# One transformer layer on 8 cores: stacks of high and low parts moved from TensorE to DMA, weights loaded and split in pieces

## The chip, the cores and the metric

The kernel runs on the 8 cores of one Trainium2 chip. Each core works alone on its own share of the batch (4 of 32 sequences); nothing passes between cores. The metric is the device time in microseconds (us) of the slowest core. Each core has five engines with instruction queues of their own: TensorE (PE in the rows; its weight loads are PEld), VectorE (DVE), ScalarE (ACT), GpSimd (POOL) and SyncE (SP, which issues every DMA of this kernel). Each queue runs in order; a wait on a semaphore holds everything behind it on the same engine.

## The reference

One pre-norm layer over x of shape (32, 256, 128): attention with 16 heads of 8 and relative position tables, then a mixture of 8 experts, each token taking its best two.

```python
def _L0_attn_ref(x, W_qkv, b_qkv, W_out, b_out, rel_emb_k, rel_emb_v):
    idx = jnp.arange(s)
    dist = jnp.clip(idx[None, :] - idx[:, None], -R, R) + R      # R = 64
    pe_k, pe_v = rel_emb_k[dist], rel_emb_v[dist]
    qkv = (x @ W_qkv + b_qkv).reshape(b, s, 3, H, hd)
    ...
    score = jnp.einsum('bhqd,bhkd->bhqk', q, k) + jnp.einsum('bhqd,qkd->bhqk', q, pe_k)
    attn = jax.nn.softmax(score, axis=-1)
    ctx = jnp.einsum('bhqk,bhkd->bhqd', attn, v) + jnp.einsum('bhqk,qkd->bhqd', attn, pe_v)
    ...
    return ctx @ W_out + b_out

def _L0_ffn_ref(x, gate_kernel, w0_kernel, w1_kernel, wo_kernel):
    gate_logits = jnp.einsum('ble,en->bln', x, gate_kernel)
    top_k_weights, top_k_indices = jax.lax.top_k(gate_logits, TOP_K)
    ...
    layer_mult = jax.nn.silu(layer_w0) * layer_w1
    intermediate = jnp.einsum('blnh,nhe->blne', layer_mult, wo_kernel)
    return jnp.einsum('blne,bln->ble', intermediate, weights)

x = x + _L0_attn_ref(_layernorm(x), ...)
x = x + _L0_ffn_ref(_layernorm(x), ...)
```

## The kernel before

The program is one list of time slots. Slots 0 to 63 are attention: a core has 4 sequences (b = 0 to 3), each sequence has two units of 8 heads (u = 2b, 2b + 1), and each unit has 8 slots, one for every 32 queries (n = 0 to 7), so slot = 8u + n and a sequence takes 16 slots. From slot 27 on (FFN_SLOT) every slot also holds one or two halves of an expert's hidden layer (`hidden`, `output`); after slot 63 only these are left. All five engines walk through the same slots, each in its own order.

What a slot does in attention. PE computes the scores (`scores`: lines 507 and 516), DVE the negated row maximum (line 954, tile nmax), ACT the exponentials (line 801, tile prob). SP stores the probabilities near the diagonal to DRAM (`store_p`, line 290) and, in every even slot s, loads those of slots s - 2 and s - 1 back in skewed order (`load_prel`, line 300, four DMAs, tile prel), after a wait for the landing of both stores. Four slots later than the scores (LT = LB = 4) PE transposes the loaded band (`band_transposes`, line 541) and then the probabilities (`transposes`, line 528); ACT copies the second out (line 809), ACT or DVE the first; POOL masks some of them (`mask_far`, line 375); every fourth slot PE multiplies with the values (`context`, lines 565 to 571). So the load issued in slot s is needed by PE in slot s + 2, behind the scores of that slot and ahead of those of the next.

Preparation of a sequence and what follows on its attention are placed by two tables in half slots. PRE counts from the first slot of the sequence: sums, the norm, transposes, the projection of q and k (PROJECT, `take_qk` on DVE), then HI_LO: ACT rounds q and k to fp32r (`hi_parts`, line 736) and DVE takes what is left (`lo_parts`, line 890). POST counts from four slots after its last one: context rows, the output projection (OUT_PROJ, with `residual` on DVE and `rstd_2` on POOL), then XS: DVE normalises (`normalise_2`, line 986, tile cn) and PE transposes the result (line 687), ACT copies it, and so on to the gate.

The stacks. Scores need, for every group g of 4 heads, a tile qk[:, b % 2, g, w, :] whose 128 rows are the four products of parts: for q (w = 0) high, high, low, low, for k (w = 1) high, low, high, low. Before, PE builds it: `stack` (lines 459 and 460) multiplies 32 rows of qk_hi and qk_lo by a selection matrix `sel` into a PSUM bank, four matmuls for each of 16 stacks, and ACT copies the bank out (`take_stack`, line 742). The rows are ordered head by head (32 rows a head). POOL then spreads each stack to the tile a2 (`build_a2`, line 361, 128x1024). For the first two stacks ACT and DVE read the PSUM bank themselves at the start (lines 748, 750, 945, 948). The two stacks of a unit are placed at STACK0, STACK1 and STACK2, STACK3 of PRE, that is in slots 16b - 5, 16b - 4, 16b and 16b + 2; the first unit's two stand ahead of slot 0.

The experts' weights. w0, w1 and wo are 1 MB each and are loaded once, each by one DMA: LOAD_SLOT gives slots 2, 9 and 20, and slot 1 for the x of the third and fourth sequence. w0 and w1 land in the tile ffn, which the experts use from slot 27 on, and POOL splits each in two instructions of 128x2048 in slots 5 and 12 (lines 422 and 424).

The program before the loop has its own order: the first projection goes to a bank of its own, DVE builds masks and tables in between.

Of the kernel before, what the change touches and what calls it, by code (L numbers as in the profile page):

```python
# [87 lines left out]
def layer_program(nc, x, w_qkv, small, sel_in, ek_win, pick_in, w0, w1, wo, out):  # L88
    ctx = ExitStack()
    with ctx:  # L90
# [176 lines left out]
        def _(sp):  # L267
            sp.dma_start(resid[:, 0, :, :], x_v[0]).then_inc(s_x[0], 16)
# [34 lines left out]
            for slot in range(SLOTS + 1):  # L303
                if slot < UH * NU:
                    store_p(slot)
                t = slot - 1
                if 0 <= t < UH * NU and t % 2 == 1:
                    load_prel(t // UH, t % UH - 1)
                if slot in LOAD_SLOT[0:2]:
                    i = LOAD_SLOT.index(slot)  # L310
                    if i == 1:
                        sp.wait_ge(s_part, 2)
                    sp.dma_start(stage.rearrange("p (n h) -> p n h", n=NE),
                                 (w0, w1)[i].rearrange("n e h -> e n h")).then_inc(s_stage, 16)
                if slot == LOAD_SLOT[3]:
                    for b in range(2, NB):
                        sp.dma_start(resid[:, b, :, :], x_v[b]).then_inc(s_x[b], 16)
                if slot == LOAD_SLOT[2]:
                    sp.dma_start(wo_sb[:, :, :, :], wo.rearrange("n (m p) e -> p n m e", p=P)).then_inc(s_wo_in, 16)
# [7 lines left out]
        def _(gp_):  # L327
# [27 lines left out]
            def build_a2(u, g2):  # L355
                b, half = divmod(u, UB)
                g = 2 * half + g2
                gp_.wait_ge(s_stk[g], b + 1)
                if u >= 2:
                    gp_.wait_ge(s_s, UH * (u - 1))  # L360
                gp_.tensor_tensor(a2[:, u % 2, g2, :, :],  # L361
                                  qk[:, b % 2, g, 0, :].bitcast(F32).unsqueeze(2).to_broadcast([P, S, GH]),
                                  head4[:, :].unsqueeze(1).to_broadcast([P, S, GH]), ALU.mult).then_inc(s_a2, 1)

            def mask_far(t):
# [7 lines left out]
                if t == 2:  # L373
# [815 lines left out]
```

## Time and profile before

| | us |
|---|---|
| median of 3 runs (slowest core) | 306.58 (303.36 to 306.96) |
| profiled execution, slowest core | 308.22 |
| its span from first to last instruction, core 2 | 306.4 |
| spans of the eight cores | 294.6 to 306.4 |
| PE busy | 258.1 (84%) |
| DVE busy | 178.1 (58%) |
| ACT busy | 144.6 (47%) |
| POOL busy | 79.3 (26%) |
| DMA on SP's queue | 22.84 MB, 31.5% of 16 DMA engines |

A share of busy time is an average over a start, an attention stretch, a stretch with experts in it, and an end; which engine is waited for has to be read for each. The page's second part has a digit for each fortieth of the span (7.7 us): the busy share in tenths, for PEclk the clock granted to PE in tenths of its full 2.4 GHz (5 is 1.2 GHz). In a timeline row the bracket at the end says how long the engine sat idle before it, and for what.

### The profile page before, as it was taken

The numbers are of one execution on the slowest core, as the hardware profiler recorded it, in microseconds if no ns is written. First come the engines' busy times: TensorE is split into PE (matmuls) and PEld (weight loads), VectorE is DVE, ScalarE is ACT, GpSimd is POOL, SyncE is SP. The second block draws the span as 40 slices with busy tenths as digits, with TensorE's granted clock in tenths as the row PEclk, the third lists the DMA queues.
The fourth block names the chain that finished last, engine by engine and source line by source line (L and its number), as shares of the span: only waits on it lengthen the run. The fifth ranks groups of instructions, "written<-read, shape, count | busy, mean of one in ns | idle before, by whom it ended". The sixth has DMA issues, their size and how long they took to land.

```text
span 306.4 us, 8830 instructions; the slowest of 8 cores (294.6 to 306.4 us)
## 1 busy us (share of the span) xinstructions
PE 258.1 (84%) x3470; PEld 219.2 (72%) x3470; DVE 178.1 (58%) x422; ACT 144.6 (47%) x321; POOL 79.3 (26%) x89
## 2 busy tenths in 40 slices
PE   6586467982996739999999599999998999898894
PEld 2364356762774627888889498898887788888894
DVE  3976325469265525583565537645675654549884
ACT  2335324451463424766656436666575755422220
POOL 3534470179131200632312003432120021000000
PEclk9859859596799957999999859999999999999999
DMA  6206744552223641333333212352333333100000
GB/s 137 71 16 122 182 97 73 147 148 52 63 64 103 179 97 42 96 84 67 84 79 75 57 38 65 78 109 68 87 74 71 81 86 94 28 0 2 18 2 17
DMA packets 42472, 23.39 MB, mean 76 GB/s; under 512 B 8512, under 2 KB 41664, under 8 KB 42432
## 3 DMA queue, kind: packets, MB, share of 16 engines
q1 hardware_dynamic: 42432, 22.84, 31.5%
q8 instruction: 28, 0.46, 0.7%
q14 instruction: 12, 0.10, 0.1%
HBM read 13.19 MB, written 9.63 MB: 74 GB/s over the span
## 4 chain that ended last, share of the span: by engine, by line
PE 65%; DMA 12%; DVE 9%; issue 6%; SPq 4%; ACT 3%; POOL 0%; DVEq 0%; ACTq 0%; POOLq 0%
PE o_b L606 10%; PE pt_b L528 7%; DMA pscr<-prob 6%; PE s_b L516 6%; PE rt_b L565 5%; PE h_b L592 5%; DMA prel<-pscr 5%; PE rt_b L541 4%; PE s_b L507 4%; PE h_b L594 4%; PE h_b L593 4%; SPq L300 3%; DVE nmax L954 2%; PE rt_b L568 2%; ACT prob L801 2%
## 5 line engine op out<-in xcount | busy, mean ns | idle before, releaser
L954 DVE TENSOR_REDUCE nmax<-s_b 128x2 f32<-128x512 f32 x51 | 35.2, 690 | 55.4 <-PE s_b L516 55.3
L801 ACT ACTIVATE prob<-s_b,nmax 128x256 f32<-128x256 f32 x102 | 42.8, 470 | 39.6 <-DVE nmax L954 39.6
L375 POOL TENSOR_TENSOR pm<-pT,tri 128x256 f32<-128x256 f32 x32 | 23.4, 732 | 128.4 <-ACT pT L809 103.7
L809 ACT ACTIVATE pT<-pt_b 128x512 f32<-128x512 f32 x64 | 38.3, 599 | 27.2 <-PE pt_b L528 25.3
L528 PE MATMUL pt_b<-small_sb,prob 128*128 128x128 f32 x256 | 42.7, 294 | 0.0
L541 PE MATMUL rt_b<-small_sb,prel 128*128 128x128 f32 x128 | 27.2, 297 | 16.4 <-DMA prel<-pscr 14.7
L606 PE MATMUL o_b<-wo_sb,ffn 128*128 128x128 f32 x256 | 35.0, 281 | 3.5 <-DVE resid L1046 3.4
L361 POOL TENSOR_TENSOR a<-qk,head 128x1024 fp32r<-128x1024 f32 x14 | 26.7, 1907 | 40.4 <-ACT qk L742 40.4
L606 PEld LDWEIGHTS o_b<-wo_sb,ffn 128*128 128x128 f32 x256 | 32.1, 196 | 4.5 <-DVE ffn L1035 3.7
L528 PEld LDWEIGHTS pt_b<-small_sb,prob 128*128 128x128 f32 x256 | 33.6, 154 | 0.1
L592 PE MATMUL h_b<-xw_hi,w_hi 128*128 128x256 f32 x100 | 32.4, 324 | 0.0
L541 PEld LDWEIGHTS rt_b<-small_sb,prel 128*128 128x128 f32 x128 | 16.6, 152 | 19.1 <-issue 13.6
L507 PE MATMUL s_b<-qk,a 128*128 128x256 f32 x102 | 26.6, 345 | 3.6 <-DVE qk L948 3.0
L594 PE MATMUL h_b<-xw_hi,w_lo 128*128 128x256 f32 x100 | 28.7, 287 | 0.0
L817 ACT ACTIVATE rT<-rt_b 128x256 f32<-128x256 f32 x41 | 15.8, 384 | 27.4 <-PE rt_b L541 27.3
L593 PE MATMUL h_b<-xw_lo,w_hi 128*128 128x256 f32 x100 | 28.6, 286 | 0.0
L516 PE MATMUL s_b<-ek,a 64*32 64x72 f32 (+15 forms) x816 | 24.8, 301 | 0.0
L565 PE MATMUL rt_b<-pT,val 128*32 128x128 f32 x512 | 21.8, 290 | 2.3 <-issue 1.3
L592 PEld LDWEIGHTS h_b<-xw_hi,w_hi 128*128 128x128 f32 x100 | 19.4, 194 | 2.2 <-issue 0.7
L507 PEld LDWEIGHTS s_b<-qk,a 128*128 128x128 f32 x102 | 17.0, 210 | 4.9 <-issue 3.3
L832 ACT ACTIVATE ffn<-h_b 128x512 f32<-128x512 f32 x25 | 15.0, 599 | 11.2 <-PE h_b L594 11.2
L1046 DVE SCALAR_TENSOR_TENSOR resid<-o_b,wf,resid 128x128 f32<-128x128 f32 x64 | 19.3, 343 | 1.3 <-PE o_b L606 1.3
(155 smaller groups left out, 488.7 us busy)
## 6 DMA issues: line engine op xcount, KB each, us to landing
prel<-pscr SPq DMA_DIRECT2D x128, 64.0 KB, 2.3
pscr<-prob SPq DMA_DIRECT2D x32, 160.0 KB, 2.3
pscr<-prob SPq DMA_DIRECT2D x16, 128.0 KB, 1.8
ffn<-w SPq DMA_DIRECT2D x2, 1024.0 KB, 8.7
pscr<-prob SPq DMA_DIRECT2D x16, 96.0 KB, 1.8
resid<-x SPq DMA_DIRECT2D x4, 128.0 KB, 4.1
out<-resid SPq DMA_DIRECT2D x4, 128.0 KB, 1.9
small_sb<-small SPq DMA_DIRECT2D x1, 397.0 KB, 6.2
```

The costliest lines, as they stand in the source:

```text
L507: mm(o[:, g2, 0:S], a2[:, u % 2, g2, QS * n:QS * n + QS, :].rearrange("p q h -> p (q h)"), qk[:, b % 2, 2 * half + g2, 1, :], start=True, ...
L516: last = mm(o[32 * i:32 * i + 32, g2, k0:k0 + width], a1[rows, u % 2, oct_, :, :].rearrange("p q h -> p (q h)"), ek[rows, c, j0:j0 + width ...
L528: last = tr(PT[:, S * g2 + P * kc:S * g2 + P * kc + P], prob[:, v % 2, n, g2, P * kc:P * kc + P], ident)
L541: last = tr(RT[:, P * g2:P * g2 + P], prel[:, n, g2, :], ident)
L565: mm(o_of(g2, m), val[:, b % 2, kc, UH * half + GH * g2 + m, :], pT[:, k, :, g2, kc, m, :], start=(kc == 0), stop=False)
L592: mm(o_m, w01_hi[:, i, e, cols], xw_hi[:, b % 2, :], start=True, stop=False)
L593: mm(o_m, w01_hi[:, i, e, cols], xw_lo[:, b % 2, :], start=False, stop=False)
L594: last = mm(o_m, w01_lo[:, i, e, cols], xw_hi[:, b % 2, :], start=False, stop=True)
L606: last = mm(OB[:, D * c:D * c + D], act_of[j % RING][:, S * m + P * c:S * m + P * c + P], wo_sb[:, e, m, :], start=(m == 0), stop=(m == NM ...
L801: f(prob[:, u % 2, n, g2, :], logits(slot)[:, g2, 0:S], ACT.Exp, bias=nmax[:, slot % 2, g2:g2 + 1], scale=1.0).then_inc(s_exp, 1)
L809: f(pT[:, hu % 2, hp, :, :, :, :].rearrange("p x c h q -> p (x c) h q"), PT[:, :].rearrange("p (a q h) -> p a h q", a=NG * NC, h=GH), ACT. ...
L954: V.tensor_reduce(nmax[:, slot % 2, :], logits(slot)[:, :, 0:S], AX.X, ALU.max, negate=True).then_inc(s_mx, 1)
```

## The change

1. Stacks: `stack` leaves PE and ACT. SP copies the rows inside SBUF with six DMAs a stack, and the 128 rows are now ordered by part (32 rows of the four heads for each of the four products). `sel`, its load of 256 KB and its cast are gone; head4 is built for the new order. Everyone who waited for s_stk now waits for 96 (six DMAs by 16). The first a2 tiles are built from SBUF.
2. `build_a2` on POOL is in four pieces of 128x256.
3. w0, w1 and wo are loaded in eight pieces of 128 KB, one in a slot (W_SLOT: from slots 2, 10 and 18 on), each behind the slot's other DMAs; POOL splits each piece two slots later. The x of the third and fourth sequence are loaded in slots 5 and 9.
4. `normalise_2` has its own place NORM_2, one half slot ahead of XS. HI_LO is divided: HI (ACT) one half slot later, LO (DVE) two.

```diff
-PRE = {"SUMS": -42, "NORM": -36, "ROWS_T": -31, "PROJECT": -16, "HI_LO": -14, "STACK0": -10, "STACK1": -8,
+PRE = {"SUMS": -42, "NORM": -36, "ROWS_T": -31, "PROJECT": -16, "HI": -13, "LO": -12, "STACK0": -10, "STACK1": -8,
-POST = {"CX0": -6, "CX1": 2, "CN_T": 4, "OUT_PROJ": 6, "XS": 10, "GATE": 12, "GE": 14, "GATE_SUM": 15, "WEIGHTS": 16}
+POST = {"CX0": -6, "CX1": 2, "CN_T": 4, "OUT_PROJ": 6, "NORM_2": 9, "XS": 10, "GATE": 12, "GE": 14, "GATE_SUM": 15, "WEIGHTS": 16}
-LOAD_SLOT = (2, 9, 20, 1)
+W_SLOT = (2, 10, 18)
+X_SLOT = (5, 9)
...
+            def stack(b, g):
+                sp.wait_ge(s_hi, b + 1)
+                sp.wait_ge(s_lo, b + 1)
+                if b >= 2:
+                    sp.wait_ge(s_s, UB * UH * (b - 1))
+                rows, k = slice(32 * g, 32 * g + 32), b % 2
+                sp.dma_start(qk[0:32, k, g, :, :].bitcast(F32), qk_hi[rows, k, :, :].bitcast(F32)).then_inc(s_stk[g], 16)
+                sp.dma_start(qk[32:64, k, g, 0, :].bitcast(F32), qk_hi[rows, k, 0, :].bitcast(F32)).then_inc(s_stk[g], 16)
+                sp.dma_start(qk[32:64, k, g, 1, :].bitcast(F32), qk_lo[rows, k, 1, :].bitcast(F32)).then_inc(s_stk[g], 16)
+                sp.dma_start(qk[64:96, k, g, 0, :].bitcast(F32), qk_lo[rows, k, 0, :].bitcast(F32)).then_inc(s_stk[g], 16)
+                sp.dma_start(qk[64:96, k, g, 1, :].bitcast(F32), qk_hi[rows, k, 1, :].bitcast(F32)).then_inc(s_stk[g], 16)
+                sp.dma_start(qk[96:128, k, g, :, :].bitcast(F32), qk_lo[rows, k, :, :].bitcast(F32)).then_inc(s_stk[g], 16)
...
-            sp.dma_start(sel_f, sel_in.rearrange("p g m -> p (g m)")).then_inc(s_sel, 16)
...
+            stack(0, 0)
+            stack(0, 1)
...
                 if slot < UH * NU:
                     store_p(slot)
+                for hs in (2 * slot, 2 * slot + 1):
+                    if hs in STACK:
+                        stack(*STACK[hs])
                 t = slot - 1
                 if 0 <= t < UH * NU and t % 2 == 1:
                     load_prel(t // UH, t % UH - 1)
...
+                for i, w in enumerate((w0, w1)):
+                    e = slot - W_SLOT[i]
+                    if 0 <= e < NE:
+                        if i == 1:
+                            sp.wait_ge(s_part, 2 * (e + 1))
+                        sp.dma_start(stage[:, HID * e:HID * e + HID], w[e]).then_inc(s_stage[e], 16)
+                e = slot - W_SLOT[2]
+                if 0 <= e < NE:
+                    sp.dma_start(wo_sb[:, e, :, :], wo[e].rearrange("(m p) d -> p m d", p=P)).then_inc(s_wo_in, 16)
...
-                gp_.tensor_tensor(a2[:, u % 2, g2, :, :],
-                                  qk[:, b % 2, g, 0, :].bitcast(F32).unsqueeze(2).to_broadcast([P, S, GH]),
-                                  head4[:, :].unsqueeze(1).to_broadcast([P, S, GH]), ALU.mult).then_inc(s_a2, 1)
+                for k in range(4):
+                    cols = slice(R * k, R * k + R)
+                    gp_.tensor_tensor(a2[:, u % 2, g2, cols, :],
+                                      qk[:, b % 2, g, 0, cols].bitcast(F32).unsqueeze(2).to_broadcast([P, R, GH]),
+                                      head4[:, :].unsqueeze(1).to_broadcast([P, R, GH]), ALU.mult).then_inc(s_a2, 1)
...
+            def split_weights(i, e):
+                k = NE * i + e
+                landed = stage[:, HID * e:HID * e + HID]
+                gp_.wait_ge(s_stage[e], 16 * (i + 1))
+                gp_.tensor_copy(w01_hi[:, i, e, :], landed).then_inc(s_part, 1)
+                gp_.wait_ge(s_part, 2 * k + 1)
+                gp_.tensor_tensor(w01_lo[:, i, e, :], landed, w01_hi[:, i, e, :].bitcast(F32),
+                                  ALU.subtract).then_inc(s_part, 1)
...
-                if hs in XS:
-                    normalise_2(XS[hs])
+                if hs in NORM_2:
+                    normalise_2(NORM_2[hs])
```

How the change moves instructions, at two places.

SP, slots 11 to 13, before: the stores of slots 11 and 12, the load of the band of slots 10 and 11, and the next pair's two stores and load.

```order
L290 DMA pscr<-prob 128x2x160 x2
L300 DMA prel<-pscr 32x4x128 x4
L290 DMA pscr<-prob 128x2x160
L290 DMA pscr<-prob 128x2x128
L300 DMA prel<-pscr 32x4x128 x4
```

SP in the changed kernel, from the end of slot 11 to the end of slot 12 (six rows like the six of qk stand behind the store of slot 11 too):

```order
L333 DMA ffn<-w 128x256
L306 DMA pscr<-prob 128x2x160
L275 DMA qk<-qk_hi 32x512
L276 DMA qk<-qk_hi 32x256
L277 DMA qk<-qk_lo 32x256
L278 DMA qk<-qk_lo 32x256
L279 DMA qk<-qk_hi 32x256
L280 DMA qk<-qk_lo 32x512
L316 DMA prel<-pscr 32x4x128 x4
L333 DMA ffn<-w 128x256
```

The six copies of a stack now stand between the slot's store and its load, and a piece of weights behind it.

DVE, slots 24 to 26, before (nmax is the row maximum; cn is written by `normalise_2`, qk_lo by `lo_parts`):

```order
L883 TENSOR_SCALAR qk<-lx_b,small_sb 128x256
L1054 COPY rT<-rt_b 128x256
L954 TENSOR_REDUCE nmax<-h_b 128x2
L890 TENSOR_TENSOR qk_lo<-qk,qk_hi 128x512
L986 TENSOR_SCALAR cn<-resid,mv,rstd 128x128 x2
L1054 COPY rT<-rt_b 128x256
L993 TENSOR_TENSOR xw_lo<-xs,xw_hi 128x256
L954 TENSOR_REDUCE nmax<-s_b 128x2
```

The same stretch of DVE in the changed kernel:

```order
L886 TENSOR_SCALAR qk<-lx_b,small_sb 128x256
L1055 COPY rT<-rt_b 128x256
L987 TENSOR_SCALAR cn<-resid,mv,rstd 128x128 x2
L955 TENSOR_REDUCE nmax<-h_b 128x2
L1055 COPY rT<-rt_b 128x256
L994 TENSOR_TENSOR xw_lo<-xs,xw_hi 128x256
L955 TENSOR_REDUCE nmax<-s_b 128x2
L894 TENSOR_TENSOR qk_lo<-qk,qk_hi 128x512
```

The second norm has moved ahead of the maximum of slot 25, and the low parts behind the maximum of slot 26.

## Rows read from the trace of the kernel before

**Rows 1.** The page: clock granted to PE in 40 slices, in tenths of full speed.

```profile
PEclk9859859596799957999999859999999999999999
```

**Rows 2.** Three stretches: length; busy PE, PEld, DVE, ACT, POOL; PEclk, DMA share, GB/s.

```profile
18.00:121.00 103.00, 74.79 (x1051) 58.69 (x1052) 54.84 (x115) 43.07 (x94) 37.86 (x31) 0.79 0.41 101
121.00:255.00 134.00, 128.71 (x1910) 113.51 (x1910) 78.61 (x188) 82.94 (x190) 32.38 (x34) 0.96 0.33 76
255.00:306.40 51.40, 43.73 (x470) 41.45 (x458) 33.76 (x91) 13.90 (x30) 1.66 (x3) 1.00 0.10 23
```

**Rows 3.** PE's waits over the span: us in total, times, longest.

```profile
PE rt_b L541 <- DMA prel<-pscr: 14.7, 7, 5.2
PE lx_b L687 <- DVE cn L986: 8.5, 3, 3.5
PE lx_b L483 <- DVE a L898: 5.6, 1, 5.6
```

**Rows 4.** Timeline (start us, us, engine, line), weights and prel, slots 2 to 25.

```profile
27.68 0.43 SPq L313 DMA_DIRECT2D ffn<-w  x1
...
40.70 0.66 PE L541 MATMUL rt_b<-small_sb,prel 128*128 128x128 f32 x2 [5.25 <-DMA prel<-pscr]
...
109.12 0.66 PE L541 MATMUL rt_b<-small_sb,prel 128*128 128x128 f32 x2 [2.89 <-DMA prel<-pscr]
```

**Rows 5.** Timeline, DVE and POOL, 64 to 76 us.

```profile
67.50 6.51 DVE L873 TENSOR_SCALAR xn<-resid,mv,rstd 128x128 f32<-128x128 f32 x2
67.57 4.51 POOL L424 TENSOR_TENSOR w_lo<-ffn,w_hi 128x2048 fp32r<-128x2048 f32 x1
72.04 1.90 POOL L361 TENSOR_TENSOR a<-qk,head 128x1024 fp32r<-128x1024 f32 x1
```

**Rows 6.** Timeline, 173 to 175 us: the second norm in slot 41.

```profile
173.26 0.69 DVE L890 TENSOR_TENSOR qk_lo<-qk,qk_hi 128x512 fp32r<-128x512 f32 x1 [1.42 <-ACT qk_hi L736]
174.62 0.66 PE L687 MATMUL lx_b<-small_sb,cn 128*128 128x128 f32 x2 [3.53 <-DVE cn L986]
```

**Rows 7.** Engines in four stretches at the lower clock (columns of rows 2).

```profile
36.60:46.90 10.30, 6.20 (x70) 5.21 (x74) 2.23 (x4) 2.45 (x6) 7.75 (x5) 0.50 0.45 91
70.80:81.00 10.20, 5.95 (x84) 5.27 (x88) 6.58 (x8) 2.27 (x5) 5.18 (x5) 0.50 0.14 32
108.30:118.60 10.30, 5.97 (x52) 4.64 (x53) 3.46 (x8) 3.35 (x7) 0.00 (x0) 0.50 0.24 60
173.20:183.40 10.20, 8.78 (x53) 8.10 (x54) 5.06 (x18) 3.14 (x8) 0.00 (x0) 0.50 0.13 34
```

**Rows 8.** Timeline, PE in slot 27: one stack, then the first expert.

```profile
120.84 0.38 PE L459 MATMUL lx_b<-qk_hi,sel 32*128 32x256 f32 x1
...
121.50 0.39 PE L592 MATMUL h_b<-xw_hi,w_hi 128*128 128x256 f32 x1
```

**Rows 9.** Timeline, the start.

```profile
10.48 0.69 DVE L890 TENSOR_TENSOR qk_lo<-qk,qk_hi 128x512 fp32r<-128x512 f32 x1
14.13 1.21 DVE L945 TENSOR_TENSOR a<-rt_b,head 128x1024 fp32r<-128x1024 f32 x1
16.65 0.77 PE L507 MATMUL s_b<-qk,a 128*128 128x256 f32 x2 [3.03 <-DVE qk L948]
```

**Rows 10.** The tile prel: issue ns min/median/max, landing; timeline of two loads and their use.

```profile
L300 SPq DMA_DIRECT2D prel<-pscr x128: 320/430/1860, 25.8 to 260.8; - x128
DMA to landing us min/median/max: 1.8/2.3/6.7
126.02 2.33 SPq L300 DMA_DIRECT2D prel<-pscr  x4
133.05 0.38 PE L541 MATMUL rt_b<-small_sb,prel 128*128 128x128 f32 x2
139.17 1.84 SPq L300 DMA_DIRECT2D prel<-pscr  x4
147.59 0.38 PE L541 MATMUL rt_b<-small_sb,prel 128*128 128x128 f32 x2
```

More of the change, by code:

```diff
@@ L247, in after @@
             return 2 * (UB * UH * (b + 1) + LB) + POST[stage_]
-        SUMS, NORM, ROWS_T, PROJECT, HI_LO = ({before(k, b): b for b in range(1, NB)}
-                                              for k in ("SUMS", "NORM", "ROWS_T", "PROJECT", "HI_LO"))
+        SUMS, NORM, ROWS_T, PROJECT, HI, LO = ({before(k, b): b for b in range(1, NB)}
+                                              for k in ("SUMS", "NORM", "ROWS_T", "PROJECT", "HI", "LO"))
         STACK = {before(f"STACK{g}", b): (b, g) for b in range(NB) for g in range(4) if b > 0 or g > 1}
@@ L308, in _ @@
                     load_prel(t // UH, t % UH - 1)
[L309 to L319, printed above, removed]
+                for i, w in enumerate((w0, w1)):
[7 more added lines that the diff above has]
+                    sp.dma_start(wo_sb[:, e, :, :], wo[e].rearrange("(m p) d -> p m d", p=P)).then_inc(s_wo_in, 16)
+                if slot in X_SLOT:
+                    b = 2 + X_SLOT.index(slot)
+                    sp.dma_start(resid[:, b, :, :], x_v[b]).then_inc(s_x[b], 16)
                 for b in range(NB):
@@ L417, in _ @@
                     add_bout(ADD_BOUT[slot])
-                if slot - 3 in LOAD_SLOT[0:2]:
-                    i = LOAD_SLOT.index(slot - 3)
-                    w_hi, w_lo = (w[:, i, :, :].rearrange("p n h -> p (n h)") for w in (w01_hi, w01_lo))
-                    gp_.wait_ge(s_stage, 16 * (i + 1))
-                    gp_.tensor_copy(w_hi, stage).then_inc(s_part, 1)
-                    gp_.wait_ge(s_part, 2 * i + 1)
-                    gp_.tensor_tensor(w_lo, stage, w_hi.bitcast(F32), ALU.subtract).then_inc(s_part, 1)
+                for i in range(2):
+                    e = slot - 2 - W_SLOT[i]
+                    if 0 <= e < NE:
+                        split_weights(i, e)
         @block.tensor
@@ L452, in project @@
                     lx_taken.append((s_qk32, b * 2 + 2))
-            def stack(b, g, o=LX):
-                pe.wait_ge(s_hi, b + 1)
-                pe.wait_ge(s_lo, b + 1)
-                rows = slice(32 * g, 32 * g + 32)
-                for w in range(2):
-                    mm(o[:, S * w:S * w + S], sel[rows, 2 * w, :], qk_hi[rows, b % 2, w, :], start=True, stop=False)
-                    last = mm(o[:, S * w:S * w + S], sel[rows, 2 * w + 1, :], qk_lo[rows, b % 2, w, :],
-                              start=False, stop=True)
-                last.then_inc(s_stk_ps, 1)
-                if o is LX:
-                    lx_taken.append((s_stk[g], b + 1))
             def spread(u, k, o=LX):
@@ L620, in _ @@
             keep_busy(BUSY[1])
-            pe.wait_ge(s_selr, NG + 1)
-            stack(0, 0, PT)
-            stack(0, 1, RT)
+            pe.wait_ge(s_selr, NG)
             spread(0, 0, OB)
@@ L632, in st_pre @@
                     project(PROJECT[hs])
-                if hs in STACK:
-                    lx_free()
-                    stack(*STACK[hs])
                 if hs in VALUES:
@@ L887, in lo_parts @@
                 if b >= 2:
-                    dve.wait_ge(s_stk_ps, (b - 1) * 4)
+                    for g in range(4):
+                        dve.wait_ge(s_stk[g], 96 * (b - 1))
                     dve.wait_ge(s_sp_ps, (b - 1) * UB * 2)
```

65 lines of the change are left out of this document (27 added, 38 removed).

## The prediction, made before the changed kernel was run

> **What bounds the kernel now.** I began with the clock in slices [rows 1] and with three stretches [rows 2]. From 121 us on PE is busy for 128.71 of 134.0 us: there the kernel is PE's own work. From 18 to 121 us, slots 0 to 26, it is not: PE is busy for 74.79 of 103 us, and the clock averages 0.79 where it is 0.96 behind. The last 51 us hold only experts, and the change touches them at one small place. So a matmul taken away is worth its time only behind 121 us; ahead of it, waits count.
>
> PE's waits [rows 3] have three kinds. Seven times, all ahead of 121 us, PE stands at line 541 for the loaded band (14.7 us in all, 5.2 the longest). Three times, 8.5 us, it stands at the transpose of the second norm (slots 25, 41 and 57). Once, 5.6 us, it stands for a PSUM bank that DVE hasn't emptied. The timeline says why:
> - The load of w0 is issued at 27.68 us; behind it PE waits 5.25 us for the band, at 40.70. After wo's load PE waits 2.89 us at 109.12 [rows 4]. One MB lies in front of small stores and loads on the same rings.
> - DVE's two short normalisations at 67.50 take 6.51 us, beside POOL's 4.51 us instruction on the weights and the 1.90 us one for a2 behind it [rows 5].
> - DVE takes the low parts at 173.26, only after ACT's high parts, and the second norm behind them; PE has waited 3.53 us by 174.62 [rows 6].
>
> After each kind the clock is at half: four stretches of 10.2 us at 0.50, each begun in or just after such a wait, with 6.20, 5.95, 5.97 and 8.78 us of PE work in them [rows 7]. At 2.4 in place of 1.2 GHz that work would take about half: 3.1, 3.0, 3.0 and 4.4 us less, 13.5 together. (It is an upper value: part of a matmul's recorded time doesn't scale.)
>
> **The change, part by part,** against the span of 306.4 us.
>
> *Waits removed, 22.2 us.* The pieces of 128 KB no longer hold the band for 5.25 and 2.89 us, 8.1 together. The lock between POOL and DVE goes: the instruction of 4.51 us becomes eight of about 0.56, in different slots, and DVE's instruction can slip in between two of them; 5.6 us. The second norm now stands on DVE ahead of the slot's maximum, and its inputs are there a slot earlier, so its 8.5 us go. What hides the moved norm is DVE's slack: it is busy for 54.84 us of the 103 [rows 2].
>
> On the second: the row shows 6.51 us for two short instructions, and 4.51 + 1.90 = 6.41 us of POOL beside them [rows 5]. The Trainium skill, SBUF — State Buffer, section "Who interferes with whom", says that the pair of ports which DVE and GpSimd share is an exclusive lock for a whole instruction. By that rule the wait of a DVE instruction is bounded by one POOL instruction, 4.51 us before and about 0.56 after, and the sum would be the same; the trace agrees, with 6.51 beside 6.41.
>
> *Clock, 13.5 us,* from those four stretches.
>
> *Stacks off PE, 5 us.* From a stack's first matmul to the next instruction is 0.66 us (120.84 to 121.50 [rows 8]). Eight of the 14 stacks in the slots (27, 28, 32, 34, 43, 44, 48, 50) lie in the stretch that is PE's own work: 8 x 0.66 = 5.3, taken as 5. The other six I count at nothing, since PE waits for the band there anyway. ACT loses its copies of the stacks, but no wait of PE ends on one.
>
> *The start, +3.1 us.* Now the low parts end at 11.17 (10.48 + 0.69) and the scores begin at 16.65 [rows 9]. In the changed kernel SP then issues twelve DMAs. The trace has no copy inside SBUF; the nearest row is the load of the band, also on 32 rows, with 0.32 / 0.43 / 1.86 us to issue and 1.84 us for four, 0.46 each [rows 10]. 12 x 0.46 = 5.5, so the last begins at 16.3; 2.3 us to its landing [rows 10], then DVE's a2 of 1.21 us [rows 9]: 19.8 us. Bounds: at 0.32 and the shortest landing, 1.8 us, 17.7 us (+1.1); at 0.58 each (the 2.33 us for four at 126.02) 20.9 us (+4.3). No gain is possible here, since four short matmuls did it before. I take the middle.
>
> *Six issues ahead of the band's loads, +9 us in slots 2 to 18 and +1 behind.* The stacks of slots 2, 12, 16, 18 stand between the store and the load: 6 x 0.46 = 2.8 us each. In slot 12 the six of slot 11 also hold the store back, about 1 us more. Together 12.2 us. There is no slack ahead of 121 us, as the seven waits show; but slots 16 and 18 follow each other closely, and a part of one delay is inside the other: 9. Queued behind the stack are this slot's load, the piece of weights and the next store, and PE's transpose two slots on waits for them. In the experts' stretch there is slack: the load issued at 126.02 + 2.33 lands 2.3 us later, about 130.7, and is used at 133.05, 2.4 us spare (slot 28); the one at 139.17 has 4.3 us [rows 10]. So slots 32, 34, 48 and 50 cost nothing; slots 28 and 44 about 0.5 each.
>
> *Pieces on SP's queue, +3 us.* 24 issues of 0.43 [rows 4] are 10.3 us where three were 1.3, and SP would be nearly full in slots 10 to 20. Bounds: 0 if each falls into a wait for the exponentials, 7 if none does. POOL's total is unchanged.
>
> *Clock lost again, +7 us.* New waits of some 3 us in slots 4, 14, 18 and 20, and 7 us without matmuls at the start, are like those that were followed by the lower clock. I take two stretches at 3.0 us [rows 7] and 1 at the start; bounds 0 and 13.
>
> Sum: 3.1 - 22.2 - 13.5 - 5 + 9 + 1 + 3 + 7 = -17.6 us. The profiled execution took 308.2 us, 1.6 above the median of the runs; 306.6 - 17.6 = **289 us**.
>
> **Rivals.**
> - *The copies are issued fast and the clock stays up.* At 0.32 us an issue the start costs 1.1, the loads wait 5 instead of 9, the pieces nothing, and no new stretch at half clock comes: 2 + 4 + 3 + 7 = 16 us less, 273. For it: the shortest issues. Against it: the two groups of four shown take 1.84 and 2.33, 0.46 and 0.58 an issue [rows 10].
> - *The clock gives nothing back.* The half-clock stretches only move: 13.5 not gained, 7 not lost: 295.5. For it: half of the slots 0 to 26 still contain waits.
> - *The rings are as crowded as before.* The pieces and 16 stacks of 256 KB stretch the landings of every store and load between 2.3 and, at worst, 6.7 us [rows 10], so that the 8.1 us of waits for the band stay, and with them the clock of two stretches, 6.1: 303, no change by measurement. For it: landings ahead of 121 us are the long ones, and the load adds about a fifth to the bytes. Against it: most of the long ones lie behind the 1 MB transfers.
>
>   The Trainium skill, SBUF — State Buffer, section "Door 1: The DMA port swizzle", says that a transfer to 32 partitions reaches only 8 of 16 ports, 189 GB/s measured there. As an estimate from that figure a stack of 256 KB would occupy the rings for 1.4 us, and with five of them ahead of loads that have no slack the sum would be some 4 us worse than the -17.6 above. No row here shows it: the band's load on 32 rows takes 2.3 us for 64 KB like the others.
> - *SP becomes the bound: slower.* Each 0.1 us more an issue costs 1.2 us at the start (12), 2.4 in slots 2 to 18 (24) and 1.2 in slots 28 and 44 (12): 4.8. The gain of 17.6 is gone at 0.46 + 0.37 = 0.83 us an issue, and beyond 0.95 the kernel is 2% slower; at 1.0 it would take 315 us. For it: single issues of 1.86 us. Against it: the median of 0.43.
>
> **How the numbers follow.** Forecast (283 to 294) 0.50; fast copies and clock 0.15; clock gives nothing back 0.15; crowded rings 0.15; SP the bound 0.05. The predicted time is the forecast's, 289. The range leaves out the lower half of the second case, and the upper half of crowded rings and all of SP: 279 to 302. Two per cent, about what a measurement of this kernel can tell from no change, is 6.1 us: below 300.4 fall the first three cases and a little of the fourth, 0.82; within, 0.13; above 312.7, 0.05.
>
> **What would show it.** Right: PE has no wait at the second norm's transpose (line 688 now); no DVE normalisation above 1 us; the band's waits come in slots 4, 14, 18, 20 and not in slots 6 or 24; scores begin near 19.8 us; 121 to 255 us shrinks by over 10 us. Wrong: issues of qk rows well off 0.46 us; more than 30 us at the lower clock behind the start; loads landing later than 3 us in slots without a stack; POOL's pieces late, so that PE waits for pm or a2.

## The result, and the profile after

The changed kernel takes 319.15 us in the median of 4 runs (314.46 to 320.58); the kernel before, on the same chip, 305.69. The ratio is 1.036, 95% interval 1.020 to 1.053: slower, by about 2% at the least, where 289 us was forecast. The profiled execution took 320.58 us. The ratio is taken from the two executions in the fast state alone (median 316.51 us), which the profiled one is not: its cores 0 to 3 have a median span of 317.5 us at a clock of 0.906, cores 4 to 7 of 310.2 us at 0.915. So what a part costs is read below from the ratios (1% is 3.06 us), or from cores 4 to 7 of the profile, and where the medians of all runs say something else, both are given.

The page of the changed kernel: the clock in 40 slices, the queue that SP feeds, and the chain of work that ended last.

```profile
span 318.8 us, 8870 instructions; the slowest of 8 cores (306.7 to 318.8 us)
PEclk9556759797597998996999999959999999999999
q1 hardware_dynamic: 48768, 26.78, 37.3%
PE 43%; SPq 23%; DMA 16%; DVE 8%; issue 6%; ACT 2%; POOL 1%; DVEq 0%; ACTq 0%; POOLq 0%
```

SPq is SP issuing DMAs, and it is now 23% of the chain, in the kernel before 4%.

PE's waits, with the columns of [rows 3]:

```profile
PE rt_b L557 <- DMA prel<-pscr: 41.2, 15, 7.4
PE s_b L523 <- DVE a L948: 8.2, 1, 8.2
...
PE lx_b L698 <- DVE cn L987: 0.6, 1, 0.6
```

The wait for the second norm is down from 8.5 to 0.6 us and the one at the lock's PSUM bank is gone, as forecast. But the wait for the loaded band is up from 14.7 us in 7 waits to 41.2 in 15, and a wait of 8.2 us stands ahead of the first score.

The span, cut at DVE's maximum of slots 0, 27 and 63 (length; busy PE, PEld, DVE, ACT, POOL; PEclk, DMA share, GB/s):

```profile
0.00:24.70 24.70, 11.79 (x49) 5.64 (x49) 12.68 (x27) 4.55 (x7) 6.16 (x21) 0.68 0.32 75
24.70:126.80 102.10, 69.34 (x1027) 54.11 (x1027) 48.81 (x114) 39.80 (x88) 44.68 (x77) 0.82 0.53 118
126.80:267.70 140.90, 127.92 (x1881) 112.08 (x1881) 76.85 (x189) 78.59 (x182) 35.67 (x58) 0.95 0.39 88
267.70:318.80 51.10, 43.32 (x454) 41.15 (x453) 33.80 (x91) 13.61 (x29) 1.66 (x3) 1.00 0.09 21
```

Against [rows 2] (18.0, 103.0, 134.0 and 51.4 us): the start has 6.7 us more, slots 0 to 26 have 0.9 less, the experts' stretch has 6.9 more, the end is unchanged. The stretch that was PE's own work, and was to lose 5 us, has turned into one with 13 us of idle PE. On cores 4 to 7, cut at the same maxima of their own, the start is 4.6 us longer than before (23.1 against 18.4 in the mean), slots 0 to 26 take the same (97.7 against 97.8), and the experts' stretch 4.9 us more (138.1 against 133.2).

The copies that build the stacks, from the view of the tile qk_hi (count: ns to issue, least / median / most; then their landing):

```profile
L276 SPq DMA_DIRECT2D qk<-qk_hi x16: 567/568/576, 13.7 to 224.3; - x16
...
DMA to landing us min/median/max: 1.8/1.9/3.5
```

The pieces of w0 and w1, and then the band's loads, from the views of the tiles ffn and prel, in the same columns:

```profile
L333 SPq DMA_DIRECT2D ffn<-w x16: 419/463/1913, 38.1 to 96.3; - x16
...
DMA to landing us min/median/max: 2.9/3.4/4.9
```

```profile
L316 SPq DMA_DIRECT2D prel<-pscr x128: 303/429/2351, 36.1 to 272.7; - x128
...
DMA to landing us min/median/max: 1.9/2.5/4.1
```

Landings are fine: the median is 2.5 us, before 2.3, and the longest 4.1, where it was 6.7 [rows 10] (the 6.7 is of this one core; on the other seven the longest was 4.0 to 4.9 before, and is 3.5 to 4.5 now). What is late is the issue. SP's timeline in slots 27 and 28 (start, us, engine, line):

```profile
128.44 0.38 SPq L306 DMA_DIRECT2D pscr<-prob  x1
128.93 1.04 SPq L275 DMA_DIRECT2D qk<-qk_hi  x1
130.02 0.57 SPq L276 DMA_DIRECT2D qk<-qk_hi  x1
...
133.16 0.51 SPq L306 DMA_DIRECT2D pscr<-prob  x1
133.78 0.51 SPq L275 DMA_DIRECT2D qk<-qk_hi  x1
...
134.96 1.92 SPq L277 DMA_DIRECT2D qk<-qk_lo  x1
...
138.83 1.95 SPq L316 DMA_DIRECT2D prel<-pscr  x4
```

and PE's in the same place, with the wait in brackets:

```profile
143.16 0.66 PE L557 MATMUL rt_b<-small_sb,prel 128*128 128x128 f32 x2 [4.53 <-DMA prel<-pscr]
```

The reader is to see two stacks, twelve issues, between the store of slot 27 at 128.44 and the load at 138.83. An issue takes 0.57 us and the next begins 0.62 after it; two are longer, 1.04 and 1.92. With the store of slot 28, caught between the stacks at 133.16, the load begins 9.9 us after the first copy.

The granted clock is at half speed for 68.1 us in nine stretches. Three of them and the sum, in the columns of [rows 7]:

```profile
9.10:29.60 20.50, 10.65 (x79) 6.63 (x77) 12.87 (x33) 5.05 (x10) 1.39 (x7) 0.50 0.19 46
...
77.40:87.60 10.20, 5.78 (x56) 4.85 (x60) 1.96 (x4) 2.03 (x4) 7.68 (x14) 0.50 0.65 132
...
142.20:149.00 6.80, 5.84 (x41) 5.41 (x41) 2.23 (x5) 2.21 (x5) 2.48 (x4) 0.50 0.43 96
...
sum 68.10, PE 47.42 PEld 36.85 DVE 28.52 ACT 19.80 POOL 20.74; mean PE 5.27 PEld 4.09 DVE 3.17 ACT 2.20 POOL 2.30
```

In the kernel before it was some 58 us, as an estimate from its mean clock (0.905 over 306.4 us, so twice 0.095 of the span; the same sum gives 68.2 here, from 0.893). The nine lie at the late start and at waits for the band: the last one shown begins in the wait that ends at 143.16.

### The profile page after: what moved, and what is told of

Its sections match the earlier page's. It is cut to its first block, busy times and chain, and to the rows that moved or that the text cites. A ratio compares the mean times of both kernels' runs of the same rounds, so it can differ in the third digit from the quotient of the medians.

```text
span 318.8 us, 8870 instructions; the slowest of 8 cores (306.7 to 318.8 us)
## 1 busy us (share of the span) xinstructions
PE 252.4 (79%) x3406; PEld 213.0 (67%) x3406; DVE 172.1 (54%) x420; ACT 136.5 (43%) x306; POOL 88.2 (28%) x159
## 4 chain that ended last, share of the span: by engine, by line
PE 43%; SPq 23%; DMA 16%; DVE 8%; issue 6%; ACT 2%; POOL 1%; DVEq 0%; ACTq 0%; POOLq 0%
DMA prel<-pscr 8%; PE o_b L622 7%; SPq L316 6%; PE pt_b L544 5%; DMA pscr<-prob 5%; PE s_b L532 4%; PE rt_b L557 3%; SPq L278 3%; PE s_b L523 3%; PE h_b L608 3%; SPq L277 3%; PE h_b L609 3%; PE h_b L610 3%; DVE nmax L955 2%; PE rt_b L581 2%
## 5 line engine op out<-in xcount | busy, mean ns | idle before, releaser
L557 PE MATMUL rt_b<-small_sb,prel 128*128 128x128 f32 x128 | 27.9, 304 | 41.8 <-DMA prel<-pscr 41.2
L383 POOL TENSOR_TENSOR a<-qk,head 128x256 fp32r<-128x256 f32 x56 | 32.5, 613 | 85.4 <-DMA qk<-qk_lo 85.4
L544 PE MATMUL pt_b<-small_sb,prob 128*128 128x128 f32 x256 | 44.3, 302 | 1.2 <-ACT pT L812 1.1
L622 PE MATMUL o_b<-wo_sb,ffn 128*128 128x128 f32 x256 | 34.2, 276 | 3.5 <-DVE resid L1047 3.4
L544 PEld LDWEIGHTS pt_b<-small_sb,prob 128*128 128x128 f32 x256 | 34.9, 159 | 2.0 <-ACT prob L804 1.9
L523 PE MATMUL s_b<-qk,a 128*128 128x256 f32 x102 | 27.7, 356 | 8.7 <-DVE a L948 8.2
L622 PEld LDWEIGHTS o_b<-wo_sb,ffn 128*128 128x128 f32 x256 | 31.2, 191 | 4.6 <-DVE ffn L1036 3.7
L608 PE MATMUL h_b<-xw_hi,w_hi 128*128 128x256 f32 x100 | 32.7, 327 | 0.0
L523 PEld LDWEIGHTS s_b<-qk,a 128*128 128x128 f32 x102 | 17.9, 219 | 10.3 <-issue 8.5
L581 PE MATMUL rt_b<-pT,val 128*32 128x128 f32 x512 | 20.8, 276 | 2.8 <-issue 1.9
L1055 DVE COPY rT<-rt_b 128x256 f32<-128x256 f32 x23 | 9.6, 418 | 22.2 <-PE rt_b L557 22.2
```

What stands on the lines that cost most here:

```text
L383: gp_.tensor_tensor(a2[:, u % 2, g2, cols, :], qk[:, b % 2, g, 0, cols].bitcast(F32).unsqueeze(2).to_broadcast([P, R, GH]), head4[:, :].un ...
L523: mm(o[:, g2, 0:S], a2[:, u % 2, g2, QS * n:QS * n + QS, :].rearrange("p q h -> p (q h)"), qk[:, b % 2, 2 * half + g2, 1, :], start=True, ...
L544: last = tr(PT[:, S * g2 + P * kc:S * g2 + P * kc + P], prob[:, v % 2, n, g2, P * kc:P * kc + P], ident)
L557: last = tr(RT[:, P * g2:P * g2 + P], prel[:, n, g2, :], ident)
L608: mm(o_m, w01_hi[:, i, e, cols], xw_hi[:, b % 2, :], start=True, stop=False)
L622: last = mm(OB[:, D * c:D * c + D], act_of[j % RING][:, S * m + P * c:S * m + P * c + P], wo_sb[:, e, m, :], start=(m == 0), stop=(m == NM ...
```

## The experiments

**Theory.** The copies are dear because SP's queue is in order: each stack holds SP for about 3.7 us (six issues of 0.6), and with it the load, the next store, and PE behind them. The rest of the change is worth what its terms say. **Rivals:** the pieces or the moved norm cost something unseen; the bytes on the rings are what is slow; the place of the stack in the slot is wrong, not the count of issues; the start alone makes the loss, through the clock.

### The change without its copies, and its other parts alone

In e1 the kernel before gets the pieces, the a2 in quarters, and the moved norm with its high and low parts; stacks stay on TensorE and ACT:

```
 kernel before, and:
+W_SLOT = (2, 10, 18)
+X_SLOT = (5, 9)
+        "OUT_PROJ": 6, "NORM_2": 9, "XS": 10 ...
+            def split_weights(i, e): ...
 stack(b, g) on PE and take_stack(b, g) on ACT unchanged
```

> The kernel before with everything of the change except the stacks: weights in pieces, POOL's work in pieces, second norm and high/low parts moved; TensorE and ACT build the stacks as before. If SP's time to issue the 96 copies (0.6 us each in the changed kernel's trace) is what makes the change slow, this one loses it all and keeps the gains: waits of 22.2 us gone, some 10 us of the lower clock back, 3 us for the pieces: about 280 us, at most 290. If the pieces on the DMA rings are what lengthens the landings, PE still waits for the band over 25 us in total and the time is 300 us or more.

Measured: 280.78 us (5 runs), ratio 0.921 (0.917 to 0.926). Between the ratios, 1.036 and 0.921, lie 35 us: that is what the copies alone cost (by the medians 319.15 - 280.78 = 38.4; the changed kernel's interval of 1.020 to 1.053 leaves 5 us to either side). The rest of the change gains 24 us by its ratio (25.5 by the medians, against the 306.33 of the kernel before in the same call). PE's waits and the stretches, cut at the same three slots as above:

```profile
PE rt_b L552 <- DMA prel<-pscr: 8.7, 6, 2.0
...
PE s_b L518 <- DVE qk L959: 3.4, 1, 3.4
```

```profile
0.00:17.40 17.40, 10.77 (x57) 5.38 (x57) 10.88 (x29) 4.71 (x8) 7.42 (x21) 0.89 0.39 91
17.40:101.50 84.10, 72.34 (x1051) 56.84 (x1052) 49.29 (x114) 42.81 (x94) 44.83 (x77) 0.84 0.57 123
101.50:227.30 125.80, 125.45 (x1911) 110.20 (x1912) 78.29 (x189) 82.37 (x190) 35.76 (x58) 1.00 0.36 82
```

In 125.8 us PE is idle for 0.35. Between the slowest cores of the two kernels the copies cost 7.3 us at the start, 18.0 in slots 0 to 26 and 15.1 behind them; between the means of cores 4 to 7 of both it is 5.5, 18.4 and 12.3, together 36 us.

e2 has the moved norm alone, e3 the pieces alone:

```
 e2: kernel before, and:
-       "HI_LO": -14      +       "HI": -13, "LO": -12
+       "NORM_2": 9,  if hs in NORM_2: normalise_2(NORM_2[hs])
 e3: kernel before, and W_SLOT, X_SLOT, split_weights; no change to the norm
```

> The kernel before with only the second norm and the high/low parts moved. PE's 8.5 us of waits at the second norm's transpose go, and with them the lower clock after the one in slot 41 (up to 4.4 us) and part of the one in slot 25: 293 to 298 us. If the wait only moves to another instruction (the low parts, now later, or the exponentials) it is 303 us or more.

> The kernel before with only weights, their splitting and a2 in pieces. The waits of 5.2 and 2.9 us behind the 1 MB loads and of 5.6 us behind POOL's 4.5 us instruction go, some 3 us come for 24 issues, the clock gives back 3 to 6: 290 to 296 us. If the pieces are the changed kernel's trouble (crowded rings, SP's queue) it is 306 us or more.

Measured: e2 293.35 us, 0.955 (0.949 to 0.961); e3 294.30 us, 0.961 (0.957 to 0.967). By the ratios these are 13.9 and 11.8 us, together 25.7 where e1 has 24.1: within the intervals the parts add up. In e2 PE's wait for cn is gone and the one for the PSUM bank stays; in e3 it is the other way round. PE's waits in e2, and below them those in e3:

```profile
PE rt_b L541 <- DMA prel<-pscr: 14.3, 6, 5.1
PE lx_b L483 <- DVE a L898: 4.9, 1, 4.9
```

```profile
PE rt_b L552 <- DMA prel<-pscr: 10.5, 6, 2.4
PE lx_b L698 <- DVE cn L997: 8.5, 3, 3.5
```

The waits for the band fall in e3 only from 14.7 to 10.5 us, where 8.1 us of them were to go. The rival that these parts hide a loss has fallen.

### The place of the stack in the slot

```
 changed kernel, and in SP's loop:
                 if slot < UH * NU:
                     store_p(slot)
+                t = slot - 1
+                if 0 <= t < UH * NU and t % 2 == 1:
+                    load_prel(t // UH, t % UH - 1)
                 for hs in (2 * slot, 2 * slot + 1):
                     if hs in STACK:
                         stack(*STACK[hs])
-                t = slot - 1 ... load_prel(...)
```

> The changed kernel, with a slot's stack issued behind the load of the band in place of ahead of it; the same 96 copies, the same bytes, the same rings. If it is the place in SP's queue: the load in slots 2, 12, 16, 18, 28, 32, 34, 44, 48, 50 is issued 3.6 us earlier, what is left is the hold on the next slot's store and the start; PE's waits for the band fall from 41 us to 15 or 20, the time to about 300 us. If the copies' traffic on the rings is the cause, the waits stay near 41 us and the time at 316 to 320 us.

Measured: 310.79 us, ratio 1.015 (1.010 to 1.020): by the ratios only 6.6 us back (8.4 by the medians), between the two times that were expected, and the intervals of the two kernels touch. All of it lies behind slot 27, where the mean over the eight cores is 133.7 us in place of 138.9; slots 0 to 26 take 99.4 in place of 99.7. The waits of PE for the band are 30.9 us, and there is a new one for POOL's a2, which waits for the stack:

```profile
PE rt_b L557 <- DMA prel<-pscr: 30.9, 12, 6.7
...
PE s_b L523 <- POOL a L383: 6.0, 3, 2.9
```

SP's timeline in slots 18 and 19 says why:

```profile
93.36 1.75 SPq L316 DMA_DIRECT2D prel<-pscr  x4
95.20 0.51 SPq L275 DMA_DIRECT2D qk<-qk_hi  x1
...
100.20 0.41 SPq L306 DMA_DIRECT2D pscr<-prob  x1
...
101.23 0.45 SPq L306 DMA_DIRECT2D pscr<-prob  x1
102.38 1.74 SPq L316 DMA_DIRECT2D prel<-pscr  x4
```

The stack no longer holds this slot's load, but it holds the stores of the next slots (100.20 and 101.23), and the load at 102.38 waits for them. In this in-order queue, with a store or a load in each slot, neither of the two places tried is free for six issues.

### Bytes or issues

Both kernels change only the eight stacks of the last two sequences (b of 2 and 3), and leave these with wrong contents: e5 copies an eighth of the columns with the same six issues; e6 copies all the bytes with three issues, the middle one of 64 rows of qk_hi in place of the four copies of 32 rows.

```
 e5, for b >= 2, each of the six:
-  qk[32:64, k, g, 0, :]           <- qk_hi[rows, k, 0, :]
+  qk[32:64, k, g, 0, 0:S // 8]    <- qk_hi[rows, k, 0, 0:S // 8]
 e6, for b >= 2, the four in the middle:
-  qk[32:64, k, g, 0, :], qk[32:64, k, g, 1, :], qk[64:96, k, g, 0, :], qk[64:96, k, g, 1, :]
+  qk[32:96, k, g, :, :]           <- qk_hi[0:64, k, :, :]
```

> The changed kernel with the copies of the third and fourth sequence cut to 32 of 256 columns: still six issues a stack in slots 27, 28, 32, 34, 43, 44, 48 and 50, an eighth of the bytes (the other columns keep what the first two sequences left, so the scores of the last two sequences are wrong). If SP's issue time is the cause, nothing changes: PE waits for the band some 14 us in the experts' stretch, the time stays at 316 to 320 us. If the bytes on the rings are the cause, loads land sooner, those waits go and the time falls by 8 us or more.

> The changed kernel with three copies a stack for the third and fourth sequence in place of six; the bytes are the same (one copy is of 64 rows, so the stacks of the last two sequences hold wrong rows). If SP's issue time is the cause, a stack takes 1.8 us of SP in place of 3.6: the load in slots 28 and 44 comes about 3.6 us earlier and in 32, 34, 48, 50 it is 1.8 us earlier, PE's waits for the band in the experts' stretch fall from some 14 us to 4 or less, with the lower clock behind them: 306 to 310 us. If the bytes are the cause the time stays at 316 to 320 us.

Measured: e5 322.93 us, ratio 1.056 (1.048 to 1.064), 3 us above the range expected, and no faster than the changed kernel (the intervals overlap); e6 306.14 us, ratio 0.989 (0.978 to 1.000). In e5 the short copies take SP as long as the long ones. The row of line 277 is one of the whole copies, that of 284 the same one cut short:

```profile
L277 SPq DMA_DIRECT2D qk<-qk_hi x8: 582/584/2051, 11.3 to 95.9; - x8
...
L284 SPq DMA_DIRECT2D qk<-qk_hi x8: 586/587/1129, 129.6 to 225.3; - x8
```

So the bytes are not what costs there. e6 issues 24 copies less with the same bytes. It is 14.4 us faster than the changed kernel by the ratios (13.0 by the medians). The stretch that was edited says it more closely: from the maximum of slot 27 to that of slot 63 the mean over the eight cores is 138.9 us in the changed kernel, 140.4 in e5 and 124.2 in e6, and PE waits there for the band for 11.4 to 17.3 us on the cores of e5, for 0.6 to 4.1 on those of e6. That is 14.7 to 16.2 us for 24 issues, 0.61 to 0.67 each, the clock included: about all of the 0.62 that an issue takes, in the stretch where the prediction had them nearly free.

The estimate from the Trainium skill that stood with the crowded rings (SBUF — State Buffer, section "Door 1: The DMA port swizzle": 1.4 us of ring time for a stack on 32 rows) does not show behind slot 27: with seven eighths of those bytes gone nothing got faster, and copies on 32 rows land in 1.9 us. For slots 2 to 18, where it was to cost some 4 us, e5 is no test.

### Another queue

In e7 TensorE, ACT and DVE build the first two stacks as in the kernel before; the other fourteen are SP's copies as in the changed kernel. In e8, which is e7 otherwise, POOL's queue issues those fourteen, ahead of a2 in the same slot.

```
 e7: changed kernel, and:
-            stack(0, 0)
-            stack(0, 1)                          # SP, ahead of the loop
+            stack_pe(0, 0, PT)
+            stack_pe(0, 1, RT)                   # PE; ACT and DVE take them
 e8: e7, and:
-            for hs in ...: stack(*STACK[hs])     # SP's loop
+            for hs in ...: stack_gp(*STACK[hs])  # POOL's loop, gp_.dma_start, same six copies
```

> The changed kernel with the first two stacks built by TensorE, ACT and DVE as before the change (selection matrix in the new order of rows); the other 14 by DMA. The twelve issues at the start took 7.4 us in the changed kernel. The scores should begin near 16.7 us in place of 23 or 24 and the time fall by 6 to 7 us, to about 312 us. If the delay at the start is hidden by something later in the first slots, it falls by less than 3 us.

> As e7_start_pe, and the other 14 stacks' copies are issued by GpSimd's queue in place of SP's, in the same slots. If it is SP's queue that matters and not the rings, PE's waits for the band fall to those of e1_pieces_norm (9 us) and the time to 276 to 284 us, unless GpSimd's own issues hold up its masks and a2. If the rings are the cause the time stays at 308 us or more.

Measured: e7 316.56 us, from 308.14 to 321.92 over 4 runs: too scattered to say what the start is worth. e8 281.93 us, ratio 0.918 (0.911 to 0.926). The same fourteen stacks, with the same bytes on the same chip, are 34.6 us cheaper by the medians when SP doesn't issue them; against e7's lowest run it would be 26, and the closer pair is e10 and the changed kernel, below. The copies of e8 are also on a queue of another kind (its page has q0 software_dynamic with 3.68 MB), so that e8 alone doesn't tell SP's time from the queue; e5 and e6, with all copies on SP, do. In e8 PE's wait for the band is

```profile
PE rt_b L587 <- DMA prel<-pscr: 16.8, 9, 4.0
```

and its stretches, cut at the same slots:

```profile
17.30:104.00 86.70, 66.02 (x1027) 51.53 (x1028) 49.66 (x115) 39.31 (x88) 59.08 (x107) 0.88 0.59 135
104.00:226.10 122.10, 120.79 (x1879) 105.96 (x1880) 76.42 (x188) 78.05 (x182) 58.46 (x105) 1.00 0.50 102
```

POOL's timeline has the first two of a stack's six copies:

```profile
119.65 0.54 POOL L397 DMA_DIRECT2D qk<-qk_hi  x1
120.18 0.50 POOL L398 DMA_DIRECT2D qk<-qk_hi  x1
```

Each costs 0.50 us there, so a stack takes 3 us of an engine that had slack.

Behind slot 27 the kernel of e8 takes 122.1 us and that of e1 125.8: that is the gain that the stacks off PE were to bring, 3.7 us (4.2 in the mean over the cores, 121.6 against 125.8). In slots 0 to 26 it loses 2.6 (4.4 in the mean, 85.1 against 80.7). Whether these go to POOL's own issues or to the bytes on the rings, as that estimate had it, no run here tells.

### Both together, and the start by itself

e9 takes TensorE's stacks in slots 0 to 18 and POOL's copies from slot 27 on. e10 is the changed kernel with its first two stacks on SP, as they are, and the other fourteen on POOL.

```
 e9:  e8, and:
+      if STACK[hs][0] < 2: stack_pe(b, g, LX) on PE, take_stack(b, g) on ACT
+      else: stack_gp(b, g) on POOL
 e10: changed kernel, and:
       stack(0, 0); stack(0, 1) on SP unchanged
-      for hs in ...: stack(*STACK[hs])      # SP's loop
+      for hs in ...: stack_gp(*STACK[hs])   # POOL's loop
```

> The kernel of e8_pool_issue, with the stacks of the first two images (slots 0 to 18) built by TensorE and ACT as before, and only those of the last two (slots 27 to 52) copied, issued by POOL's queue. In slots 0 to 18 e8's PE waited 16.8 - 1.2 = 15.6 us for the band, and the kernel with TensorE's stacks (e1) 8.7 us in the whole of its run; in slots 27 on PE was bound, and a stack off PE gives back 0.66 us each, 5 us for eight. Theory (the place decides: copies are dear where the band waits, and free where PE is bound): 272 to 278 us, below both e1 (280.8) and e8 (281.9). Rival (PE's 5 us are given back, as copies and PE's stacks come out alike): 279 to 283 us.

> The changed kernel with its first two stacks as they are (copied, issued by SP, ahead of the first score), and the other fourteen issued by POOL's queue. Against e8_pool_issue, whose first two stacks TensorE built, it gives the price of the start alone, away from the noise of e7. Theory (the start costs what nmax of slot 0 moved, 23.4 to 24.2 against 18.0 us, and nothing takes it back): e8's 281.9 + 4 to 6 = 286 to 288 us. Rival (a late start is made up behind it, since the band waits there anyway): 281 to 284 us.

Measured: e9 281.52 us (280.22 to 284.51, 5 runs), so the rival: no better than e1 or e8. Its stretches say where the expected 4 us went. Slots 0 to 26 take 81.9 us in the mean over the cores, near e1's 80.7, as hoped. Behind slot 27 it is 124.0 where e8 has 121.6: cores 0 and 3 have 121.2 us, the other six 124.0 to 125.5. On those six, and not on the two, one short normalisation of DVE takes 2.8 to 3.0 us, beside instructions of POOL that follow each other without a gap, and PE waits for the PSUM bank that DVE is late to empty. The slowest core has

```profile
112.86 3.69 DVE L920 TENSOR_SCALAR xn<-resid,mv,rstd 128x128 f32<-128x128 f32 x2
113.44 2.32 POOL L386 TENSOR_TENSOR a<-qk,head 128x256 fp32r<-128x256 f32 x4
115.72 1.41 POOL L414 TENSOR_TENSOR pm<-pT,tri 128x256 f32<-128x256 f32 x2
117.58 0.71 PE L531 MATMUL lx_b<-wqkv_sb,xnT 128*128 128x128 f32 x4 [2.02 <-DVE a L946]
```

The same row of POOL's instructions stands there on cores 0 and 3 too, where DVE gets through in 1.1 us for both: what decides it the profile doesn't say. No run takes the wait away, so that it is the whole of the 4 us is not shown.

e10 285.97 us, ratio 0.936 (0.932 to 0.940), 5.3 us above e8 by the ratios and 4.0 by the medians: the price of twelve copies ahead of the first score. DVE's first maximum stands at 22.27 in e10 and at 17.28 in e8, 5.0 us:

```profile
19.47 1.22 DVE L967 TENSOR_TENSOR a<-qk,head 128x1024 fp32r<-128x1024 f32 x1 [5.07 <-DMA qk<-qk_lo]
22.27 0.69 DVE L974 TENSOR_REDUCE nmax<-s_b 128x2 f32<-128x512 f32 x1 [1.57 <-PE s_b L551]
```

These are rows of e10's timeline; the same maximum in e8's:

```profile
17.28 0.69 DVE L991 TENSOR_REDUCE nmax<-s_b 128x2 f32<-128x512 f32 x1 [1.42 <-PE s_b L562]
```

In the mean over the cores the first maximum is 4.9 us later than in e8 (23.2 against 18.2), and that of slot 63 still 3.2 us (228.2 against 225.0): a late start is for the most part not made up behind it.

e10 is also the closest pair to the changed kernel: only the queue of fourteen stacks differs. By the ratios (0.936 and 1.036) that is 31 us, at the ends of the intervals 25 to 37. In the mean over the cores slots 0 to 26 take 83.4 us in place of 99.7, and the experts' stretch 121.7 in place of 138.9.

## Why the prediction was wrong, point by point

**Right.** *What bounds it, and that waits count ahead of 121 us.* *The second norm:* 8.5 us of waits and a stretch of clock worth 4.4, 12.9 together; e2 gained 13.9. *The lock between POOL and DVE:* the wait at the PSUM bank, 5.6 us, is 1.0 in e1 and e3, and in the changed kernel's profile no short normalisation of DVE takes longer than 0.77 us on any core. That agrees with the rule on the exclusive lock that was cited (the Trainium skill, SBUF — State Buffer, section "Who interferes with whom"). The bound that the prediction drew from it, one POOL instruction, is not safe: in e9 one such normalisation takes up to 2.98 us beside POOL instructions of 0.6 to 0.7 us without a gap between them, in e10 up to 2.81. *The pieces' landing:* 3.4 us in place of 8.7. *Stacks off PE:* 5 us taken, 3.7 to 4.2 seen behind slot 27 in e8, but only where SP does not issue them. *Where the band's waits come:* slots 4, 14, 18 and 20 have them, and slots 6 and 24 have none; but eleven more slots have them, six of these behind slot 27, which were not named.

**Half right: pieces and clock.** The pieces' terms were 8.1 and 5.6 of waits, 9.1 of the clock's 13.5 (the first three stretches), less 3 of issues: 19.8 us. e3 gained 11.8; of the 8.1 us of waits for the band it removed 4.2. With the norm the gaining terms made 32.7, and e1 shows 24 to 25.5. What is missing lies with the waits of 0.4 to 2.0 us for the band that stay in slots 0 to 22 (six in e1), and with stretches at half clock that followed some of them: the clock there is 0.84 in e1, 0.79 before. That it would be near full there was a step that missed, by 7 to 9 us with these waits; it would still have left the kernel faster.

**The step that failed: what the copies cost on SP's queue.** The prediction had +3.1 at the start, +9 in slots 2 to 18, +1 behind, +7 of clock, -5 off PE: +15. They cost 35. In its parts:
- *The issue.* "6 x 0.46 = 2.8 us each". The nearest row, the band's load, was taken for a copy inside SBUF; a copy takes 0.57 us and the next begins 0.62 after it, so 3.7 us for a stack at best, and 4.2 to 5 where one issue takes 1 or 2 us. The upper bound of 0.58 was close to the middle. By the prediction's own slope (4.8 us for each 0.1) the step from 0.46 to 0.62 gives 7.7 us, and no more: the price alone does not make the loss.
- *The start.* "+3.1", bounds 1.1 to 4.3. The twelve issues take 7.4 us (13.06 to 20.45) where 5.5 were taken. By the first maximum it costs 5.0 us in e10, and 4 to 5 of the whole.
- *The experts' stretch.* "Slots 28 and 44 about 0.5 each", "slots 32, 34, 48 and 50 cost nothing". This is the largest miss: 12.3 us on cores 4 to 7 (15.1 on the slowest) in place of 1 - 5. For slot 28 only the six issues of slot 28 were put against 2.4 us of slack. The six of slot 27 stand ahead of its store as well, just as the prediction had counted for slots 11 and 12. Twelve issues and a store are 9.9 us there, against 2.4 of slack, and PE waits 4.53 in slot 30, and 4.53 once more in slot 46, behind the stacks of slots 43 and 44. Slots 34, 36, 50 and 52 have waits of 0.7 to 1.1 us, where nothing was counted. e6 shows the price: an issue taken away in this stretch gives 0.61 to 0.67 us.
- *Slots 2 to 18.* "There is no slack", "9". It was 18.0 to 18.4 with its clock: PE waits 6.4, 7.4 and 4.6 us in slots 4, 14 and 18, where some 3 were foreseen. A stack holds not this slot's load alone: the stores of the next slots, and with them the next loads. e4 shows it by moving the stack behind the load, and getting back only 6.6 us of 35, none of it in these slots.
- *Clock lost again.* "+7, bounds 0 and 13". It stands at half for 68.1 us, with 47.4 us of PE work in it; in e1's stretches the mean is 0.84 and 1.00 where the changed kernel has 0.82 and 0.95, and 0.68 against 0.89 at the start. As an estimate, e1's mean clock (0.941 over 278.4 us) makes 33 us at half; the changed kernel has 35 more, with 0.70 us of PE work in each (47.4 of 68.1), half of it lost: 12 us, near the upper bound. Part of it came where none was taken: the same instructions behind slot 27 keep PE busy for 126.2 us on cores 4 to 7, and for 120.9 in e8.

**The rivals.** "SP becomes the bound: slower" was the right one, with a chance of 0.05. Its condition was wrong too: it was to need 0.83 us an issue to lose the gain, and 0.6 was enough, as the issues weigh on more than those 48 places. Crowded rings are excluded as the cause of the 35 us, by e5 behind slot 27 and by e10, which keeps the bytes and loses 31 of them; the 4.4 us that e8 loses to e1 in slots 0 to 26 could be theirs. Two of the signs of being wrong that the prediction named are there: issues at 0.57 us, not 0.46, and 48 us at the lower clock behind the start.

## What to carry to other kernels

Work taken off a busy engine and given to a DMA queue costs that queue's time by the count of issues, and hardly by their bytes (4 to 64 KB here); ask first what else that queue does in order, and whether every slot of it carries something that the critical engine waits for. Count the issues of neighbouring slots together, against the slack of the first transfer behind them. A queue of another engine, that has slack, is the first thing to try: here it turned 319 us into 286 with the same copies (e10), and into 282 where TensorE kept the first two stacks (e8). Large loads cut in pieces, and an operation of DVE moved ahead of its slot's main work, are worth taking alone: 280.8 us, the best of all that ran here, together with e8 and e9, which can't be told from it.

## What the runs showed that I had not expected

- A copy inside SBUF on 32 rows takes SP 0.57 us to issue, the band's load from HBM 0.43 in the median, POOL's queue 0.50 for the same copy. Seven eighths less bytes change nothing (0.59).
- A short normalisation of DVE, 0.34 us at the least, takes 2.8 to 3.0 us on six cores of e9 beside small POOL instructions that stand without a gap. On the other two, beside the same row of them, it takes 0.7 at most. Pieces alone don't keep DVE free for certain.
- Single issues on SP take 1.0 to 2.4 us in every kernel here; what they wait for the profile doesn't say.
